# Grouped attention, far half: value products six chunks behind the scores, a copy moved between two root steps, high parts split over chunks 20 and 21

### What does this kernel compute?

```python
def global_latent_attn(x, wq, w_kv_down, w_k_up, w_v_up, wo):
    q = split_heads(x @ wq, H)
    latent = x @ w_kv_down
    k = split_heads(latent @ w_k_up, KVH)
    v = split_heads(latent @ w_v_up, KVH)
    q, k = (rope(q, BASE_G), rope(k, BASE_G))
    q, k = (qk_norm(q), qk_norm(k))
    k, v = (repeat_kv(k), repeat_kv(v))
    causal = i[:, None] >= i[None, :]
    return merge_heads(sdpa(q, k, v, causal)) @ wo
...
x = x + global_latent_attn(rmsnorm(x, norm1_w), ...)
x = x + local_gqa_attn(rmsnorm(x, norm2_w), ...)    # causal, window of 32
```

### What does the change do?

Three things are moved, all in the far half. The value products follow the scores by six chunks instead of four (`FAR_LAG`); in the near half the distance stays four. On VectorE the copy of the last unit's quotients stands after the first of the two root steps instead of after both. On GpSimd the two high-part roundings of unit m+2, both at chunk 22 before, stand at chunk 20 (queries) and chunk 21 (keys), each with its own count on the semaphore. No operation is added or removed.

```diff
--- before.py
+++ after.py
@@ -1160,11 +1160,16 @@
             [[(0, 0, 0, 0, BAND, 2), (1, P, 0, BAND, BAND, 2), (2, 2 * P, 0, 2 * BAND, BAND, 2)], [], [(3, 3 * P, 1, 0, P, 4)], []])
 PT = 4 * sum(LATENT.pitches)
 LAG = 4
+FAR_LAG = LATENT.per_slot
 UNITS2 = 2 * B
 
 
 def plan(m):
     return LATENT if m < B else NEAR
+
+
+def lag(m):
+    return FAR_LAG if m < B else LAG
 
 
 def chunks_before(m):
@@ -1229,7 +1234,7 @@
         even = st.counter("even_steps", 3)
         root = st.counter("root_steps", 10)
         unit_ready = st.counter("unit_ready")
-        high = st.counter("high_parts")
+        high = st.counter("high_parts", 2)
         low = st.counter("low_parts")
         qk_turned = st.counter("qk_turned", 3)
         stacked = st.counter("stacked", 3)
@@ -1339,11 +1344,15 @@
                     _, ro = halves(rot[:, :, :])
                     pool.tensor_tensor(ro, prod[2][:, :, :, :], prod[3][:, :, :, :], ALU.add).then_inc(odd.sem, 1)
 
+            def high_part(m, which):
+                if which == 0:
+                    pool.wait_ge(unit_ready.sem, unit_ready.at(m))
+                    need(pool, qk_turned, qk_turned.at(m - 1))
+                pool.tensor_copy(parts_of(which, 0), whole(which)).then_inc(high.sem, 1)
+
             def high_parts(m):
-                pool.wait_ge(unit_ready.sem, unit_ready.at(m))
-                need(pool, qk_turned, qk_turned.at(m - 1))
-                pool.tensor_copy(parts_of(0, 0), whole(0))
-                pool.tensor_copy(parts_of(1, 0), whole(1)).then_inc(high.sem, 1)
+                high_part(m, 0)
+                high_part(m, 1)
 
             def pad_v(m):
                 p = m % 2
@@ -1391,8 +1400,8 @@
                     if c == 15 and near:
                         x = of(k.x, m)
                         pool.tensor_tensor(x, x, of(h, m), ALU.add).then_inc(h_in_x.sem, 1)
-                    if c == 22 and m + 2 < UNITS2:
-                        high_parts(m + 2)
+                    if c in (20, 21) and m + 2 < UNITS2:
+                        high_part(m + 2, c - 20)
 
         @block.scalar
         def _(act):
@@ -1524,11 +1533,11 @@
                     ins.then_inc(pv_done.sem, 1)
 
             def values_at(m, c):
-                if m > 0 and c < LAG:
-                    s, i = divmod(plan(m - 1).chunks + c - LAG, plan(m - 1).per_slot)
+                if m > 0 and c < lag(m - 1):
+                    s, i = divmod(plan(m - 1).chunks + c - lag(m - 1), plan(m - 1).per_slot)
                     values(m - 1, s, i)
-                if m < UNITS2 and c >= LAG:
-                    s, i = divmod(c - LAG, plan(m).per_slot)
+                if m < UNITS2 and c >= lag(m):
+                    s, i = divmod(c - lag(m), plan(m).per_slot)
                     values(m, s, i)
 
             def turn_sums(m):
@@ -1662,18 +1671,25 @@
                 dve.wait_ge(root.sem, root.at(m, 2))
                 dve.tensor_scalar(ss[:, :], ss[:, :], 1.0 / HD, 1e-6, ALU.mult, ALU.add).then_inc(root.sem, 1)
 
-            def roots(m):
+            def root_step(m, i):
+                a, b = ((-0.703952253, 1.68191391), (-0.5, 1.5))[i]
+                dve.wait_ge(root.sem, root.at(m, 4 + 3 * i))
+                dve.tensor_tensor(w1[:, :], w0[:, :], w0[:, :], ALU.mult).then_inc(root.sem, 1)
+                dve.wait_ge(root.sem, root.at(m, 5 + 3 * i))
+                dve.scalar_tensor_tensor(w1[:, :], w1[:, :], a, ss[:, :], ALU.mult, ALU.mult).then_inc(root.sem, 1)
+                dve.wait_ge(root.sem, root.at(m, 6 + 3 * i))
+                dve.scalar_tensor_tensor(w0[:, :], w1[:, :], b, w0[:, :], ALU.add, ALU.mult).then_inc(root.sem, 1)
+
+            def first_root(m):
 
                 dve.wait_ge(root.sem, root.at(m, 3))
                 need(dve, unit_ready, unit_ready.at(m - 1))
                 dve.tensor_scalar(w0[:, :].bitcast(I32), ss[:, :].bitcast(I32), -0.5, 1595932665.0, ALU.mult, ALU.add).then_inc(root.sem, 1)
-                for i, (a, b) in enumerate(((-0.703952253, 1.68191391), (-0.5, 1.5))):
-                    dve.wait_ge(root.sem, root.at(m, 4 + 3 * i))
-                    dve.tensor_tensor(w1[:, :], w0[:, :], w0[:, :], ALU.mult).then_inc(root.sem, 1)
-                    dve.wait_ge(root.sem, root.at(m, 5 + 3 * i))
-                    dve.scalar_tensor_tensor(w1[:, :], w1[:, :], a, ss[:, :], ALU.mult, ALU.mult).then_inc(root.sem, 1)
-                    dve.wait_ge(root.sem, root.at(m, 6 + 3 * i))
-                    dve.scalar_tensor_tensor(w0[:, :], w1[:, :], b, w0[:, :], ALU.add, ALU.mult).then_inc(root.sem, 1)
+                root_step(m, 0)
+
+            def roots(m):
+                first_root(m)
+                root_step(m, 1)
 
             def units(m):
                 dve.wait_ge(root.sem, root.at(m))
@@ -1759,9 +1775,10 @@
                 squares(m + 2)
                 if m > 0:
                     divide(m - 1)
-                roots(m + 2)
+                first_root(m + 2)
                 if m > 0:
                     copy_aT(m - 1)
+                root_step(m + 2, 1)
                 units(m + 2)
                 if m > 0:
                     add(m - 1)
```

### What does the profiler show before the change?

How to read it: one execution, slowest core, us unless ns; L and a number is a source line. 1 busy time by engine, 2 the same in 40 slices (tenths; PEclk the granted TensorE clock), 3 DMA queues, 4 the chain that set the end, 5 groups by cost and what they waited for, 6 DMA issues and landing times. The chain is left out here.

```text
span 1651.8 us, 33458 instructions
## 1 busy us (share of the span) xinstructions
PE 1306.4 (79%) x11130; PEld 844.3 (51%) x11130; DVE 1040.1 (63%) x3079; ACT 816.2 (49%) x1378; POOL 851.7 (52%) x1271
## 2 busy tenths in 40 slices
PE   4774889936988888877899378888899996875688
PEld 3663778911333333337899223333355555643556
DVE  3675434447778878844354767766666624766876
ACT  1452222311666666652232156666655555765665
POOL 3367564434335555565554667666544313666543
PEclk9996899955999999988999579998999997998799
DMA  6201222258222333042221300000000000000001
GB/s 181 49 30 49 68 70 73 58 114 165 72 71 78 83 85 84 17 125 69 75 74 55 106 1 1 2 1 1 2 2 2 2 2 1 1 1 1 1 1 52
DMA packets 86292, 79.40 MB, mean 48 GB/s; under 512 B 11775, under 2 KB 76159, under 8 KB 85824
## 3 DMA queue, kind: packets, MB, share of 16 engines
q1 hardware_dynamic: 72290, 55.07, 13.6%
q0 software_dynamic: 8640, 17.84, 3.3%
q10 hardware_dynamic: 5196, 4.35, 1.3%
HBM read 45.94 MB, written 31.28 MB: 47 GB/s over the span
## 5 line engine op out<-in xcount | busy, mean ns | idle before, releaser
L1422 ACT ACTIVATE grp_pt<-ps 128x1024 f32<-128x1024 f32 (+2 forms) x320 | 244.3, 799 | 204.5 <-PE ps L1501 126.4
L2414 DVE TENSOR_REDUCE soft_mx<-ps 128x2 f32<-128x1024 f32 (+3 forms) x256 | 201.3, 818 | 59.6 <-PE ps L2217 57.2
L2095 ACT ACTIVATE arena<-ps 128x768 f32<-128x768 f32 (+1 forms) x192 | 166.9, 881 | 99.9 <-PE ps L2250 81.4
L1022 POOL DMA_INDIRECT products<-moe_product,moe_rows_in x142 | 136.9, 964 | 145.3 <-DVE moe_product L1115 133.2
L1039 ACT ACTIVATE moe_hid<-ps 128x512 f32<-128x512 f32 x142 | 84.4, 597 | 229.6 <-issue 107.9
L1068 PE MATMUL ps<-moe_rT,moe_W_now 128*128 128x128 f32 x1136 | 160.3, 287 | 20.7 <-DVE moe_rT L1107 13.0
L1996 POOL TENSOR_SCALAR_AFFINE_SELECT arena<-arena 128x256 f32<-128x256 f32 (+1 forms) x192 | 92.7, 485 | 143.9 <-ACT arena L2095 143.1
L1521 PE MATMUL ps<-grp_pt,grp_vpad 128*32 128x160 f32 (+4 forms) x2048 | 149.2, 401 | 16.0 <-POOL grp_pt L1363 15.7
L1068 PEld LDWEIGHTS ps<-moe_rT,moe_W_now 128*128 128x128 f32 x1136 | 146.3, 201 | 25.4 <-DVE moe_rT L1107 16.0
L841 POOL DMA_INDIRECT sorted_rows<-route_row,route_target x128 | 127.7, 997 | 34.2 <-issue 30.7
L1363 POOL TENSOR_SCALAR_AFFINE_SELECT grp_pt<-grp_pt 128x256 f32<-128x256 f32 (+1 forms) x192 | 105.5, 558 | 76.3 <-ACT grp_pt L1422 75.1
(11 more groups left out here) (362 smaller groups left out, 2838.9 us busy)
## 6 DMA issues: line engine op xcount, KB each, us to landing
moe_rows_in<-sorted_rows SPq DMA_DIRECT2D x142, 65.0 KB
route_stacks<-soft_scratch_k SPq DMA_DIRECT2D x32, 192.0 KB
arena<-products SPq DMA_DIRECT2D x8, 512.0 KB, 7.5
soft_scratch_q<-soft_parts SPq DMA_DIRECT2D x16, 192.0 KB, 2.8
route_stacks<-soft_scratch_q SPq DMA_DIRECT2D x32, 96.0 KB
arena<-products SPq DMA_DIRECT2D x4, 768.0 KB, 13.5
soft_scratch_k<-soft_parts SPq DMA_DIRECT2D x15, 192.0 KB, 2.8
products<-moe_product,moe_rows_in POOLq DMA_INDIRECT x142
```

Of the source, the lines that this page charges most:

```text
L1022: pool.indirect_dma_start(k.products, bass.IndirectOffsetOnAxis(rows_in[:, s % RING, DEST_COL:DEST_COL + 1].bitcast(U32), 0), product[:, s ...
L1422: act.activation(at.pair(pt[:, s % 2, :], pair, seg)[:, :, 0:w], ring[(chunks_before(m) + c) % 2][:, :, 0:w], ACT.Exp, scale=scale).then_i ...
L2095: act.activation(LATENT.pair(pt[:, s % 2, :], pair, seg)[:, :, 0:w], ring[second_turn(n, c) % RING3][:, :, 0:w], ACT.Exp, scale=scale).the ...
L2414: ins = dve.tensor_reduce(mx[:, tile, half, :, r], ring[first_turn(n, d) % RING3][:, :, at:at + keys], AX.X, ALU.max)
```

### How fast was the old version?

| | |
|---|---|
| time, median of 3 runs | 1625.4 us (1624.96 to 1625.66) |
| profiled execution | 1651.8 us span, 33458 instructions |
| TensorE busy | 1306.4 us (79%) |
| VectorE busy | 1040.1 us (63%) |
| ScalarE busy | 816.2 us (49%) |
| GpSimd busy | 851.7 us (52%) |
| scores of the grouped stage (L1501) | 942.3 to 1363.7 us of the span |
| masks of its far half (L1363) | 944.0 to 1190.9 us |

### What did the forecast say?

TensorE's in-order work plus its true idle waits was taken to bound each far-half unit; 12 us (masks), 8 (copy) and 4 (low parts) make 24, a fifth returning leaves 19 us, about 1606 us, range 1595 to 1619.

### Did it help?

The edit saved 0.6% of the run time.

The change makes the kernel faster: 1614.4 us (median; 1610.8 to 1617.4) against 1624.5 us, ratio 0.994 with a 95% interval of 0.992 to 0.9961. That is 10 us, where 19 us were forecast. Runs of one kernel spread by up to 15 us here (the kernel before from 1614.9 to 1629.4 us), so times are compared by ratios, and the places of a gain are read from one trace per kernel.

What follows compares the result with a forecast made beforehand.

Steps and rivals of the forecast that it cites:

- that wait, 8 us: Far half, output product: TensorE waits 10.4 us in seven units for copied quotients; the earlier copy takes 8 us off.
- its unit of 28.16 us: Far half: TensorE starts each unit's query transposes 28.16 us after the last unit's (1043.05 to 1071.21) and sets the pace.
- The term for the masks, 12 us: Far half, value products: they wait 15.7 us for GpSimd's masks in the window; the longer distance takes 12 us off.
- two more chunks give 2.3 us of slack: Far half, value products: two more chunks, about 1.17 us each, give 2.3 us against mask waits of at most 3.1 us.
- The term for the low parts, 4 us: Far half, query transposes: they wait 5.9 us for low parts; earlier high parts take 4 us off.
- Two chunks earlier: Far half, GpSimd: low parts wait 17.3 us for its high parts; moving these two chunks earlier takes 4 us off.
- about a fifth should return: Far half: of 24 us taken off, about a fifth returns as waits on exponentials or on VectorE, leaving 19 us.
- The way in which it might have become slower: Chunk 20: GpSimd meets unfinished units, holding value products about 1 us in each of eight units; 1633 us, chance 0.04 slower.

### Why was the prediction right in direction and too large in size?

The forecast was 1606 us, 19 us faster; measured were 1614.4 us, 10 us faster, inside the range of 1595 to 1619 us. It took 24 us of TensorE's waits off (12 for masks, 8 for the copied quotients, 4 for the low parts) and let a fifth return. Stretches below run between the starts of the query transposes of the units named; the passage is the one from unit 8 to unit 9, where the far half hands over to the near half. That the total fell inside the range was in part luck: of the three terms one was too small and the other two gained nothing.

**The main cause of the gain is the earlier copy of the quotients.** With that part alone the kernel took 1610.2 us against 1621.4 us, a ratio of 0.9922 to the kernel before (0.9898 to 0.9947); with the whole change but the copy put back it took 1627.9 us against 1624.5 us, a ratio of 0.9998 (0.997 to 1.0026). The copy stood behind seven small VectorE operations, and TensorE, which had nothing else it was allowed to do, idled 1.33 to 1.67 us at the output product of each far unit. The forecast counted that wait, 8 us, and the wait did fall by 7.9 us from unit 2 to unit 8 (8.7 to 0.8 us with the copy moved alone). But that stretch became 12.1 us shorter (179.1 to 166.9 us), 9.3 us of it idle time and 2.8 us busy time for the same work, and the passage another 4.2 us (44.2 to 40.1 us), 2.7 us of it busy time. That term was too small.

One thing that it left out is TensorE's clock. The forecast took its unit of 28.16 us from the only one of the six that ran at a granted clock of 1.00; the others took 28.98 to 30.59 us at 0.89 to 0.94. Before, the eight products behind the wait took 1.16 to 1.89 us, 9.7 us in the six units, in the group of 1.81 us behind a wait of 1.67 us at a clock of 0.60; with the copy moved alone they took 1.16 us each time, 7.0 us in all. That it is the wait which lowers the clock is not shown: with the copy put back into the changed kernel, waits of up to 1.62 us came back and the products behind them stayed at 1.16 us in all six units, and with the copy moved alone the query transposes of units 2 to 7 took 11.1 us instead of 8.8 us, so part of the lower clock had only moved there.

**The term for the masks, 12 us, was counted as a gain and was none.** The step "two more chunks give 2.3 us of slack" held: the waits on masks fell from 15.7 to 3.6 us. But with the longer distance alone the kernel was slower (ratio 1.0059) and its stage as long as before (402.4 against 402.2 us), and with the distance set back to four chunks in the changed kernel it was no slower (0.9923 against 0.994) and its stage 6.9 us shorter. There are two reasons in the traces. In the far half what TensorE no longer waited at the masks it waited for VectorE: with the longer distance alone 12.5 us for the low parts and 6.2 us for the quotients from unit 2 to unit 8, against 5.1 and 0.5 us before. With the masks, the copy and the exponentials its waits there add up to 28.3 us, against 27.6 us before. And where the far half hands over to the near half, the last value products of unit 7 now come two chunks later; VectorE stands 5.42 us for them ahead of the statistics and of the copy of the next projection. VectorE's timeline of the changed kernel there:

```profile
1157.18 0.69 DVE L1719 COPY grp_summed<-ps 128x512 f32<-128x512 f32 x1 [5.42 <-PE ps L1530]
1157.79 0.86 DVE L1621 BATCH_NORM_STATS2 grp_bn<-grp_h 128x6 f32<-128x128 f32 x4
...
1158.98 1.36 DVE L1649 TENSOR_SCALAR grp_qkv<-ps,grp_factor 128x192 f32<-128x192 f32 x4
```

The passage took 46.1 us; with four chunks again it took 40.9 us.

**The term for the low parts, 4 us, had the wrong sign.** "Two chunks earlier" is true of the high parts on GpSimd, and VectorE's wait for them fell from 17.3 to 2.7 us. TensorE's wait for the low parts ahead of units 3 to 8 rose all the same, from 5.1 to 12.2 us. Two parts of the change do this: the longer distance alone raises it to 12.5 us; the early high parts alone leave it at 5.3 us, but added to the moved copy they raise it from 2.6 to 11.2 us. In its fixed order VectorE reaches the low parts only after it has normalized a later unit, m+3, added two expert outputs back to unit m+4 and taken its statistics. Moved to chunk 20, GpSimd's rounding runs at the same time as that normalizing. VectorE in one unit before the change, then in one after it:

```profile
1064.17 1.20 DVE L1625 TENSOR_SCALAR grp_h<-x,grp_mv,grp_rstd 128x128 f32<-128x128 f32 x4
1065.29 0.68 DVE L1597 TENSOR_TENSOR x<-arena,x 128x512 f32<-128x512 f32 x1
```

```profile
1008.84 2.59 DVE L1634 TENSOR_SCALAR grp_h<-x,grp_mv,grp_rstd 128x128 f32<-128x128 f32 x4
1011.35 1.13 DVE L1606 TENSOR_TENSOR x<-arena,x 128x512 f32<-128x512 f32 x1
...
1014.54 1.26 DVE L1704 TENSOR_TENSOR grp_quad<-grp_unit,grp_quad 128x1024 f16<-128x1024 f32 x1
```

And GpSimd after the change, beside it:

```profile
1008.74 1.35 POOL L1351 CAST grp_quad<-grp_unit 128x1024 f16<-128x1024 f32 x1
...
1010.38 0.39 POOL L1351 CAST grp_quad<-grp_unit 128x256 f16<-128x256 f32 x1
1010.72 2.03 POOL L1372 TENSOR_SCALAR_AFFINE_SELECT grp_pt<-grp_pt 128x512 f32<-128x512 f32 x3
```

The four normalizing operations take 2.59 us instead of 1.20 us while the 1.35 us rounding runs, and the first addition, beside GpSimd's masks (L1372), 1.13 us instead of 0.68 us. The high parts are ready at 1010.8 us, and the low parts start at 1014.54 us, when VectorE comes to them. With the early high parts alone VectorE was busy 127.8 us from unit 2 to unit 8, against 123.5 us before, and the time did not change (ratio 1.0005).

**What sets the pace in the first units is a loop through VectorE**: projection, norms, roots, units, normalizing, back additions, low parts, query transposes, next projection. After the change VectorE works from 996.45 to 1016.1 us there without a pause, and TensorE then waits 3.27 us for it. So the three periods from unit 2 to unit 5 did not shorten (87.4 us before, 88.0 after), and the whole gain came in the three from unit 5 to unit 8 (91.7 to 80.8 us), where the back additions have run out. With the back additions left out of the changed kernel the first three took 25.93 us each, at a clock of 1.00. The step of the forecast that failed is therefore "about a fifth should return": from unit 2 to unit 8 the waits on masks and on the copy fell by 18.2 us (11.1 + 8.7 to 0 + 1.6), and those on the low parts, the quotients and the exponentials rose by 13.7 us (5.1 + 0.5 + 2.2 to 12.2 + 6.2 + 3.1, the 12.2 being the waits ahead of units 3 to 8). That is three quarters. TensorE's idle time, length less busy time, fell by 5.8 us (28.9 to 23.1), and its busy time for the same work by 4.5 us (150.2 to 145.7); these make the 10.3 us of the far half, of which the passage takes 1.9 us back.

The way in which it might have become slower, GpSimd held at chunk 20 by units that were not ready, was not seen as a main wait: GpSimd waited 4.7 us for units in the far half, twice, and the masks held TensorE 3.6 us.

What stays open: the code behind the stage, which is the same in all these kernels, took between 308.1 and 317.2 us in the traces, at a mean granted clock from 0.91 down to 0.86. With the copy put back it took 317.2 us, with the longer distance alone 316.4 us, with the early high parts alone 316.2 us, with the copy moved alone 312.4 us, after the change 308.7 us, before it 310.3 us. Part of the timed differences lies there: putting the copy back lengthens the stage by 5.0 us and this rest by 8.5 us, and the times of that kernel reach from 1629.8 us down to 1615.0 us, within the 1610.8 to 1617.4 us of the changed one. So that the copy carries the gain is shown, but how much of it is gained in the stage and how much by the clock behind it is not. What decides that clock was not settled. The moved copy and the longer distance without the early high parts were not tried together.

### What carries over to other kernels?

A wait taken from the pacing engine is a gain only if the engine that it waits for next is early; before adding such waits up, follow the loop of data from one unit to the next through all engines and see whether another engine goes through it without a pause. The cheapest move was to bring a short operation that another engine is waiting for ahead of work that is needed later. Taking a wait of TensorE away can be worth more than its length, as here 12.1 us for 7.9 us; but where the clock then falls elsewhere, that extra does not come, so the busy time of the same work is to be compared too.

### What did the runs show of the hardware?

A GpSimd rounding stretches VectorE operations that run beside it: one 128x128 normalizing operation takes 332 to 428 ns before the change, and up to 1334 ns after it, when it meets a rounding of 1346 ns; the group of four grew from 1.20 to 2.59 us. In all five kernels with the rounding at chunk 20 one operation in each of the last four of these groups took 1295 to 1386 ns, and in the three with it at chunk 22 none there took over 433 ns. The Trainium skill, page "SBUF — State Buffer", section "SBUF: two separate sides", says that GpSimd and some VectorE operations share a pair of ports as an exclusive lock and that the loser waits for a whole instruction; the trace agrees: the operation that starts 0.10 us behind the start of the rounding ends 0.08 us behind its end.

TensorE's granted clock fell behind single waits, but not by their length alone: in the kernel before, the eight output products behind a wait of 1.34 us took 1.16 us in one unit and 1.89 us in the next, behind 1.67 us of idling the clock was 0.60 and 0.54, and in the changed kernel with the copy put back the products behind waits of 1.61 and 1.62 us took 1.16 us. What decides between these was not settled. The same 245 products of a unit kept TensorE busy 22.7 us at a mean clock of 1.00 and 24.6 us at 0.91.
